# Layer 0's fourth tile and first scores ahead of the first context unit

## The edit

On TensorE the fourth tile (key, second half of the tokens) and, behind the last ctx_kv, the first scores and the transposes of the values stand ahead of unit 0. Unit 0 stands behind the fifth tile, unit 1 behind the sixth. ScalarE's copies of the results out of PSUM follow the same order. VectorE's and GpSimd's programs and the queue of transfers are as they were.

```diff
@@ TensorE
-            u_pe(pe, 0)
+            l0_tile(3)
             ctx_kv(B - 1)
-            l0_tile(3)
             l0_scores(0)
             l0_vturn(0)
             l0_tile(4)
-            u_pe(pe, 1)
+            u_pe(pe, 0)
             l0_pturn(0)
             l0_tile(5)
+            u_pe(pe, 1)
             l0_values(0)
             l0_scores(1)
             l0_vturn(1)
@@ ScalarE
             split_hi(act, ("val", 0, 3))
-            u_act(act, 0)
             l0_evacuate(3)
             soft_exp(act, l0, 0, 0)
             l0_vcopy(0)
             l0_evacuate(4)
-            u_act(act, 1)
+            u_act(act, 0)
             l0_pcopy(0)
             l0_evacuate(5)
+            u_act(act, 1)
             l0_out(0)
             soft_exp(act, l0, 1, 1)
             l0_vcopy(1)
```

## What the kernel has to compute

```python
x = _layernorm(x + _L0_attn_ref(x, L0_attn_Wqkv, L0_attn_bqkv, L0_attn_Wo, L0_attn_bo), axis=-1)
x = _layernorm(x + _L0_xattn_ref(x, ctx_4096, ctx_4096), axis=-1)
x = _layernorm(x + _L0_ffn_ref(x, L0_ffn_W, L0_ffn_b, L0_ffn_A, L0_ffn_B, L0_ffn_gate_w, L0_ffn_gate_b), axis=-1)
x = _layernorm(x + _L1_attn_ref(x, L1_attn_wq, L1_attn_wk, L1_attn_wv, L1_attn_wo), axis=-1)
x = _layernorm(x + _L1_xattn_ref(x, ctx_4096, L1_xattn_Wq, L1_xattn_bq, L1_xattn_Wkv, L1_xattn_bkv, L1_xattn_Wo, L1_xattn_bo), axis=-1)
x = _layernorm(x + _L1_ffn_ref(x, L1_ffn_gate_w, L1_ffn_lora_A, L1_ffn_lora_B), axis=-1)

# _L0_attn_ref: one head of 128
qkv = jnp.einsum('bsc,cf->bsf', x, Wqkv) + bqkv
attn = jax.nn.softmax(jnp.einsum('bqd,bkd->bqk', q, k) * scale, axis=-1)
out = jnp.einsum('bqk,bkd->bqd', attn, v)
return jnp.einsum('bqd,dc->bqc', out, Wo) + bo

# _L0_xattn_ref, its part on the context alone: 8 heads
kvs = jnp.einsum('bnhd,bnhe->bhde', softmax(kh, axis=1), vh)

# _L1_xattn_ref: keys and values of the context, 8 groups of 128
k_, v_ = jnp.split(kv @ Wkv + bkv, 2, axis=-1)
```

## Where the time went without the edit

| what | before |
|---|---|
| time, median of three | 1373.72 us |
| the profiled execution's own time | 1371.03 us |
| its span | 1369.2 us |
| TensorE matmul busy | 1322.1 us (97%) |
| VectorE, ScalarE, GpSimd busy | 749.4, 613.2, 538.5 us |
| chain that ended last | PE 87%, DVE 7%, POOL 3%, ACT 2%, issue 1% |
| TensorE busy in 20 to 40, 40 to 60, 60 to 80 us | 18.50, 16.54, 19.80 us |
| granted clock in the same stretches | 1.00, 0.91, 1.00 |

### One profiled run, no edit

The page is one execution under the profiler, slowest core; times in us unless marked ns, Lnnn a source line. Parts: engine busy times, 40 slices in busy tenths (PEclk is TensorE's granted clock), DMA queues, the critical chain, the costliest instruction groups (busy, mean ns, idle before and its releaser), DMA issues.

```text
span 1369.2 us, 18503 instructions
## 1 busy us (share of the span) xinstructions
PE 1322.1 (97%) x6768; PEld 1109.1 (81%) x6768; DVE 749.4 (55%) x1438; ACT 613.2 (45%) x1744; POOL 538.5 (39%) x458
## 2 busy tenths in 40 slices
PE   7898999999999999999999988999999999999897
PEld 6777776888888888888888877888888888888776
DVE  4145326766777676667676763434343343434746
ACT  6345223443433444443444445555555555555510
POOL 4523325454444444444535335333433333343400
PEclk9999999999999999999999999999999999999999
DMA  6132122010110101010111120211111121111001
GB/s 225 46 105 87 60 102 91 23 45 26 39 39 30 41 31 47 31 47 24 47 32 47 32 69 24 70 47 54 47 54 55 46 68 48 55 47 54 16 1 62
DMA packets 45689, 72.43 MB, mean 53 GB/s; under 512 B 4512, under 2 KB 12960, under 8 KB 45600
## 3 DMA queue, kind: packets, MB, share of 16 engines
q1 hardware_dynamic: 45456, 70.98, 16.1%
q10 hardware_dynamic: 144, 0.26, 0.1%
HBM read 60.74 MB, written 10.49 MB: 52 GB/s over the span
## 4 chain that ended last, share of the span: by engine, by line
PE 87%; DVE 7%; POOL 3%; ACT 2%; issue 1%; DMA 0%; SPq 0%; DVEq 0%; ACTq 0%; POOLq 0%
PE ps L272 15%; PE ps L274 14%; PE ps L273 14%; PE ps L279 10%; PE ps L280 10%; PE ps L286 10%; PE ps L752 7%; PE ps L730 4%; ACT prob L878 1%; DVE x L387 1%; DVE m L988 1%; POOL x L335 1%; DVE stats L350 1%; POOL qT L1099 1%; POOL wtl L262 1%
## 5 line engine op out<-in xcount | busy, mean ns | idle before, releaser
L1104 POOL TENSOR_TENSOR prob<-prob,rsum 128x512 f32<-128x512 f32 x128 | 133.2, 1041 | 516.0 <-DVE rsum L1034 516.0
L272 PE MATMUL ps<-xTh,wtl 128*128 128x512 f32 x680 | 278.2, 409 | 4.9 <-DVE xTl L323 2.4
L274 PE MATMUL ps<-xTh,wth 128*128 128x512 f32 x680 | 266.6, 392 | 0.0
L273 PE MATMUL ps<-xTl,wth 128*128 128x512 f32 x680 | 265.2, 390 | 0.0
L1016 DVE TENSOR_TENSOR x<-ps,x 128x512 f32<-128x512 f32 x128 | 88.3, 690 | 221.2 <-PE ps L286 220.9
L279 PE MATMUL ps<-wouth,OTh 128*128 128x512 f32 x528 | 208.2, 394 | 0.1
L280 PE MATMUL ps<-woutl,OTh 128*128 128x512 f32 x528 | 207.4, 393 | 0.0
L272 PEld LDWEIGHTS ps<-xTh,wtl 128*128 128x128 f32 x680 | 126.6, 186 | 30.7 <-issue 5.2
L274 PEld LDWEIGHTS ps<-xTh,wth 128*128 128x128 f32 x680 | 126.4, 186 | 30.4
L273 PEld LDWEIGHTS ps<-xTl,wth 128*128 128x128 f32 x680 | 127.0, 187 | 24.6
L752 PEld LDWEIGHTS ps<-KT,qT 128*128 128x128 f32 x1024 | 133.7, 191 | 12.1 <-DVE xTl L323 2.4
(11 more groups left out here) (187 smaller groups left out, 2208.3 us busy)
## 6 DMA issues: line engine op xcount, KB each, us to landing
raw<-in_w_tile SPq DMA_DIRECT2D x99, 256.0 KB, 2.6
raw<-in_w_out SPq DMA_DIRECT2D x72, 256.0 KB, 2.6
v_kept<-qT SPq DMA_DIRECT2D x16, 256.0 KB, 2.0
k_kept<-qT SPq DMA_DIRECT2D x16, 256.0 KB, 2.0
KT<-k_kept SPq DMA_DIRECT2D x16, 256.0 KB, 3.2
VT<-v_kept SPq DMA_DIRECT2D x16, 256.0 KB, 3.7
qT<-in_ctx SPq DMA_DIRECT2D x8, 256.0 KB, 5.5
x<-in_x SPq DMA_DIRECT2D x8, 256.0 KB, 5.7
```

The lines of the kernel that those rows point to most:

```text
L272: pe.matmul(o, wl, xh, start=first, stop=False)
L273: pe.matmul(o, wh, xl, start=False, stop=False)
L274: return pe.matmul(o, wh, xh, start=False, stop=last)
L1104: pool.tensor_tensor(four(prob[:, u, :]), four(prob[:, u, :]), rsum[:, u, :].unsqueeze(2).to_broadcast([P, 4, P]), ALU.mult).then_inc(G.so ...
```

## On the chip

New time over old: 0.9967, so close to no change.

The changed kernel takes 1369.97 us (median of 14 runs, 1365.52 to 1371.62) against 1374.17 us for the kernel before (14 runs beside them, 1369.17 to 1375.56). The ratio is 0.9967, with a 95% interval of 0.9957 to 0.9978: faster by a third of a per cent, 4.5 us by the ratio (3.0 to 5.9) and 4.2 us by the medians.

What follows compares the result with a forecast made beforehand. TensorE was taken to bound the kernel where the change acts, except for one hole; -4.50 + 0.55 us for the hole and -1.8 us for the clock gave about -5.7 us, so 1368.0 us, range 1364.5 to 1372.0.

Steps and rivals of the forecast that it cites:

- The hole: TensorE ahead of the first context unit: the 4.50 us wait goes, 0.55 us of waiting before the first scores comes in.
- The clock behind the hole: First context unit: matmuls 0.43 us apart instead of 0.23 us at a fallen clock; getting this back saves 1.8 us.
- No new hole: Transposes of the probabilities: bias sums end at 48.15 us, scaling takes about 1 us, TensorE arrives at 49.9 us.
- The gain arrives at the end: Later TensorE waits are on work that itself follows TensorE, so the gain of about 5.7 us should reach the end.
- Slower by the late stores: Later first unit delays stores and queued weight loads; TensorE idles longer, clock low some 20 us, about 1381 us; chance 0.03.

## Looking back

### Why the prediction was right, and which term was off

- **The main cause.** The kernel is faster because the first context unit no longer holds TensorE while GpSimd still makes the low half of its weights. Between a transpose ahead of the moved work and the first values product behind it, 24.51 us became 19.10 us, 5.41 us less, and both profiles of the changed kernel show the 19.10 us. With only the fourth tile and the last context product moved into the wait, 5.16 us of it were had, and the kernel took 1367.53 us against 1374.65 us (ratio 0.9959, 0.9945 to 0.9973).
- **The hole.** The forecast was that a wait of 4.50 us goes and that 0.55 us come in, since the first scores now wait for the last masked copy: 3.95 us. The trace shows a new wait of 0.60 us, and 3.92 us for the hole when the clock's part is taken off. Right.
- **The clock behind the hole.** The forecast was that the first unit loses 1.8 us to a fallen clock (the trace of before has 0.50 over 44 to 46 us) and gets it back. With the old order and, in the hole, 18 matmuls whose result nobody reads, the unit ran at a granted clock of 1.00 and 1.49 us were had in the trace; the time of that kernel, 1370.78 us against 1374.65 us (ratio 0.9987, 0.9973 to 1.0002), is not clear of no change. Right in kind and a little too large: the 4.57 us of the old unit were counted against twelve steps of 0.23 us (2.76 us), while the unit at a granted clock of 1.00 took 2.84 us there, and the old unit's end was read from the chain of waits (48.04 us), where the timeline has the next product start at 47.88 us already. Over 42 to 48 us the granted clock is 0.72 with the idle hole and 1.00 with the busy one.
- **No new hole.** The forecast was that the probabilities are scaled from 48.15 us on and that their transposes don't wait. The scaling stood at 49.03 us, in an execution that ran 0.86 us late, and ended at 50.09 us; the transposes followed the unit at 51.07 us without a wait. Right.
- **The gain arrives at the end.** The forecast was that the later waits of TensorE move along and pass it on whole: 5.7 us in sum, 1368.0 us. The median moved by 4.2 us (4.5 us by the ratio), and the time fell inside the forecast range, which held anything from 1.7 to 9.2 us of gain. This is the step that was off. The later waits did keep their lengths: behind 40 us the trace's waits of TensorE differ by the old 4.5 us and the new 0.6 us, and the others agree to 0.1 us, among them six on GpSimd, 5.4 us in all, in both kernels, which the forecast did not name. What it left out is that the clock can fall behind such waits: in both profiles of the changed kernel the granted clock is 0.72 behind a wait of 2.05 us and behind one of 1.96 us, which in the first pair of profiles cost 1.59 and 1.57 us; in both profiles of the kernel before it is 1.00 there. So in these executions the 1.49 us from the clock at the hole were paid back later, and more: the mean granted clock over the whole span was 0.993 in the first profile of either kernel. What stays is the filled hole. At equal mean granted clock of a run, 0.995 or 0.991, the changed kernel is 4.5 or 4.4 us shorter. Whether the two low stretches explain the difference between 5.4 and 4.2 us over all runs stays open: with unread matmuls in both waits they were gone from the trace, yet the ratio to before stayed at 0.9966, against 0.9965 for the changed kernel; and the interval of the result, 3.0 to 5.9 us, holds 5.4 us.
- **Slower by the late stores.** The rival was that the first unit's later store delays the weight loads queued behind it. Behind 40 us no wait of TensorE on a transfer appears in the changed kernel, and the stretch around the change became shorter, not longer; nothing of it came. Its price, about 1381 us with the clock low for some 20 us, stood on no row and was the author's guess; no trace shows a low clock of that length. Behind the old hole it was low for about 3.4 us (matmuls 0.43 us apart from 44.02 to 47.41 us), and the longest low stretch of any trace here, in the opening of the old order with the busy hole, lies within 13 to 20 us (granted clock 0.54).

### What to carry to other kernels

When an engine with a fixed order waits for one operand, look for work further down its list whose operands are already there, and put just enough of it into the wait; one tile of 2.8 us and a product of 0.9 us gave nearly all of the gain here. An idle TensorE costs twice where the clock falls behind the hole (here 3.92 us for the hole and 1.49 us for the clock), and matmuls whose result nobody reads, put into the hole, tell the two costs apart. Follow a local gain through the trace by the distance between the same instructions, since later clock drops can hide it in the sum: here 5.41 us between two instructions were 1.8 us at the end of the profiled span, with 0.86 us gone for an opening that ran later and most of the rest for two such drops.

### What was not expected of the hardware

The same wait of 2.05 us, behind the same instructions, is followed by a granted clock of 0.72 in two of two profiles of the changed order and of 1.00 in two of two of the old one; the wait of 1.96 us near 229 us goes the same way. With only the tile moved the clock fell behind the first of them (0.83 over 80 to 90 us) and not behind the second (1.00 over 220 to 240 us). With the old order and the hole filled by unread matmuls it stayed at 1.00 behind both, so a clock that doesn't fall at the hole is not by itself what makes it fall later. These two are not the only places: over 790 to 800 and 1290 to 1300 us the granted clock is 0.83 in both kernels, and with only the tile moved it is 1.00 and 0.66 there. So the length of a wait alone does not say whether the clock falls behind it; what else does was not tried.
